# ACT's tables loaded ahead of the steps that wait, the first batch's bias added by VectorE, the input's second half issued after its first

### Which function is being tuned?

```
h = concatenate([tokenise(x, tok_W), txt])            # 4 x 1056 x 64
qkv = layernorm(layernorm(h)) @ qkv_w + qkv_b         # the bias of the change
attn = softmax(q @ k.T + rel_bias) * scale            # Exp
h = h + layernorm(attn @ v @ proj_w + proj_b)
y = layernorm(h)
x1 = y + causal_softmax_attention(rmsnorm(y)) @ wo.T  # Exp
probs = softmax(rmsnorm(x1) @ router_w.T)             # Exp; the two best experts
out = x1 + sum_e weight_e * (silu(f @ w1[e].T) * (f @ w3[e].T)) @ w2[e].T   # Silu
return h + out
```

### Which lines change?

There are three parts. On ACT, `router` no longer asks for Silu except in the last batch; in the passes before that the request stands in front of the wait in `aosplit1`. The request for Exp moves from behind the last `up` to just ahead of the first exponential of the second attention. For batch 0, `qkv` no longer gets its bias from a third matmul: DVE adds it in the instruction that copies the result out of PSUM, the sum of the two bias terms is formed with the weights (`wa`), and the rest of the bias preparation (`wb`) moves behind `split1`; two steps of `relq` move by one or two places. On SP, the loads of the second half of `x` for batch 0 are issued only when the first half has landed, and so every later issue of that queue comes behind this wait.

```diff
 TOK_AT = [0, 16, 30]
 X_AT = [0, 2, 4, 5, 11, 12, 14, 17, 18, 20, 22, 24, 27, 30, 33]
 NEXT_AT = [19, 21, 25, 28, 30, 32, 32, 35, 39, 43]
-BIAS_AT = [2, 3, 5, 6, 8]
+BIAS_AT = [2, 3, 8, 7, 8]
 WEIGHTS_AT = [2, 3, 4, 5, 7, 8, 10, 12, 13, 14]
 TAIL_AT = [3, 9, 13, 17, 23, 29]
 FIRST_AT = [38, 39, 40]
...
 
             v = A["x"][b].rearrange("c (u j q) v -> j c u (q v)", j=2, q=HALF)
             for g in range(2):
+                if b == g - 1:
+                    sp.wait_ge(s_xload[0], 32)
                 for j in range(2):
                     sp.dma_start(xs[64 * j:64 * j + 64, 8 * g:8 * g + 8, :, :].rearrange("p u q v -> p u (q v)"),
                                  v[j][:, 8 * g:8 * g + 8, :]).then_inc(s_xload[g], 16)
...
 
                     for part in range(2):
                         taken(pe, turned, b, part)
-                    if name == "qkv1" and b == k == 0:
-                        pe.wait_ge(s_wcast, 2)
+                    if name == "qkv1" and k == 0 and b < 2:
+                        pe.wait_ge(s_wcast, 2 + b)
                     if name == "qkv2" and b == k == 0:
                         pe.wait_ge(s_lo, 1)
                     o, _ = job(name, b, k)
...
                         w = tokens(i)
                         dst = o[0:w, n * cols:(n + 1) * cols]
                         nc.tensor.matmul(dst, ht[:, P * i:P * i + w], w_hi, start=True, stop=False)
-                        if name == "qkv1":
+                        if name == "qkv1" and b >= 1:
                             nc.tensor.matmul(dst, ones[0:REST + 1, 0:w], bias2[:, :], start=False, stop=False)
                         last = nc.tensor.matmul(dst, ht[:, P * i:P * i + w], w_lo, start=False, stop=True)
                     last.then_inc(s_job, 1)
...
                     nc.scalar.activation(pt[0:kw, g % PT_RING, 0:m * w], bank[plan.exp_bank[g]][0:kw, 0:m * w], ACT.Exp,
                                          scale=scale_).then_inc(s_exp, 1)
 
+                def E2(b, i, h, n):
+                    if PLACE[i] == n == 0 and b >= 1:
+                        table(ACT.Exp)
+                    exponents(plan.exp["E2", b, i, h, n], a2_k(i)[n], P, float(HD) ** -0.5)
+
+                def aosplit1(b, _):
+                    if b >= 1:
+                        table(ACT.Silu)
+                    hi(ao_x, s_ao1, NT * (b + 1), hl_x, s_hi_x)
+
                 def T1(b, i):
                     w = tokens(i)
                     _, o, s = job("T1", b, i)
...
                 def router(b, _):
                     act.wait_ge(s_logit, 3 * b + 3)
                     nc.scalar.activation(gate_e[:, :, :], gate_l[:, :, :], ACT.Exp).then_inc(s_gexp, 1)
-                    if b == 0:
-                        act.wait_ge(s_const, 16)
-                    table(ACT.Silu)
+                    if b == B - 1:
+                        table(ACT.Silu)
 
                 def table(function):
 
...
                         act.wait_ge(s_u, m - 2)
                     nc.scalar.activation(silu[0:r, n % 3, 0:z - a], bank[2 * pair(n)][0:r, 0:z - a],
                                          ACT.Silu).then_inc(s_silu, 1)
-                    if n == 3 * NC - 1 and b + 1 < B:
-                        table(ACT.Exp)
 
                 steps = {
                     "tok": tok, "tokT": tokT, "qkv1": qkv1, "split1": split1, "stack1": stack1, "qkv2": qkv2, "split2": split2, "stack2": stack2,
...
                     "ln2b": square_proj,
                     "ln3b": lambda b, _: square(xc, s_cent, plan.count(("ln3a", b), CENTER), s_sq_x),
                     "ln1c": lambda b, _: hi(hn, s_gain_x, plan.count(("ln1c", b), GAIN_X), hl_x, s_hi_x),
-                    "aosplit1": lambda b, _: hi(ao_x, s_ao1, NT * (b + 1), hl_x, s_hi_x),
+                    "aosplit1": aosplit1,
                     "ystart": lambda b, _: hi(hn, s_gain_x, plan.count(("ln3c", b), GAIN_X), hl_y, s_hi_y),
                     "aosplit2": lambda b, _: hi(ao_y, s_ao2, NT * (b + 1), hl_y, s_hi_y),
                     "rmsb": lambda b, _: hi(hn_y, s_gain_y, b + 1, hl_y, s_hi_y),
...
                     "turn5": lambda b, _: turn("turn5", b, ht_m),
                     "E1": lambda b, i, n: exponents(plan.exp["E1", b, i, n], a1_k(i)[n], tokens(i), 1.0),
 
-                    "E2": lambda b, i, h, n: exponents(plan.exp["E2", b, i, h, n], a2_k(i)[n], P, float(HD) ** -0.5),
+                    "E2": E2,
                 }
                 load_weights()
+                act.wait_ge(s_const, 16)
                 for s in plan.order:
                     if s[0] in steps:
                         steps[s[0]](*s[1:])
...
                     nc.vector.tensor_scalar(wa_hi[:, 192:256], w_proj, mean, None, ALU.subtract).then_inc(s_wcast, 1)
                     dve.wait_ge(s_wcast, 1)
                     nc.vector.scalar_tensor_tensor(wa_lo[:, 0:192], w_qkv, gain1[:, :], wa_hi[:, 0:192], ALU.mult, ALU.subtract)
-                    nc.vector.scalar_tensor_tensor(wa_lo[:, 192:256], w_proj, mean, wa_hi[:, 192:256], ALU.subtract, ALU.subtract)
+                    nc.vector.scalar_tensor_tensor(wa_lo[:, 192:256], w_proj, mean, wa_hi[:, 192:256], ALU.subtract, ALU.subtract).then_inc(s_wcast, 1)
+                    dve.wait_ge(s_shift, 1)
+                    link(nc.vector.tensor_tensor(par[:, BQKV:BQKV + 192], par[:, BQKV:BQKV + 192], bank[4][:, 0:192], ALU.add))
 
                 def first_bias(b, _):
 
+
                     b_qkv, b_proj, mean = par[:, BQKV:BQKV + 192], par[:, BPROJ:BPROJ + C], stat8[:, 1:2]
-                    link(nc.vector.tensor_reduce(mean, b_proj, AX.X, ALU.add))
-                    link(nc.vector.tensor_scalar(mean, mean, 1.0 / C, None, ALU.mult))
-                    nc.vector.tensor_scalar(b_proj, b_proj, mean, None, ALU.subtract)
-                    dve.wait_ge(s_shift, 1)
-                    dve.wait_ge(s_zero, 1)
-                    link(nc.vector.tensor_tensor(b_qkv, b_qkv, bank[4][:, 0:192], ALU.add))
                     nc.vector.tensor_copy(bias2[0:1, :], b_qkv[0:1, :])
                     link(nc.vector.tensor_copy(bias2[REST:REST + 1, :], b_qkv[REST:REST + 1, :]))
                     nc.vector.tensor_tensor(bias2[REST:REST + 1, :], b_qkv[REST:REST + 1, :], bias2[REST:REST + 1, :],
                                             ALU.subtract).then_inc(s_wcast, 1)
+                    link(nc.vector.tensor_reduce(mean, b_proj, AX.X, ALU.add))
+                    link(nc.vector.tensor_scalar(mean, mean, 1.0 / C, None, ALU.mult))
+                    link(nc.vector.tensor_scalar(b_proj, b_proj, mean, None, ALU.subtract))
 
                 def relative_bias(b, _):
 
...
                     if b == 0:
                         o, _, s = job("qkv1", b, k)
                         n, w = (2, P) if k < 4 else (1, REST)
-                        nc.vector.tensor_copy(qkv[0:w, 2 * k:2 * k + n, :], o[0:w, 0:192 * n].rearrange("p (i n) -> p i n", n=192)).then_inc(s, 1)
+                        nc.vector.tensor_tensor(qkv[0:w, 2 * k:2 * k + n, :], o[0:w, 0:192 * n].rearrange("p (i n) -> p i n", n=192),
+                                                par_b(BQKV, 192, n, w), ALU.add).then_inc(s, 1)
 
                 def split1(b, _):
                     dve.wait_ge(s_qk_hi, 2 * b + 1)

```

### What did one profiled run look like?

The page is one execution under the profiler, slowest core; times in us unless marked ns, Lnnn a source line. Parts: engine busy times, 40 slices in busy tenths (PEclk is TensorE's granted clock), DMA queues, the critical chain, the costliest instruction groups (busy, mean ns, idle before and its releaser), DMA issues.

```text
span 846.2 us, 17515 instructions
## 1 busy us (share of the span) xinstructions
PE 678.6 (80%) x6962; PEld 501.5 (59%) x6979; DVE 486.3 (57%) x1205; ACT 355.5 (42%) x801; POOL 126.2 (15%) x240
## 2 busy tenths in 40 slices
PE   3579983778999688888999688877997788885697
PEld 2237853455777467655776467655786477563376
DVE  1633455556444488576444488576553787753666
ACT  0132334375532535545532536545534443363431
POOL 5300024001112121000112121000112140002000
PEclk9757995689998889999998889999996899997799
DMA  8820005000002200000000000000000000000000
GB/s 154 166 52 1 2 1 102 1 2 2 2 2 47 55 2 1 11 5 2 2 2 1 1 2 2 10 6 2 2 2 2 1 1 11 5 2 1 1 1 14
DMA packets 24094, 14.32 MB, mean 17 GB/s; under 512 B 14670, under 2 KB 23886, under 8 KB 24014
## 3 DMA queue, kind: packets, MB, share of 16 engines
q1 hardware_dynamic: 23176, 12.65, 7.5%
q10 hardware_dynamic: 838, 0.55, 0.4%
HBM read 12.11 MB, written 1.09 MB: 16 GB/s over the span
## 4 chain that ended last, share of the span: by engine, by line
PE 58%; DVE 18%; ACT 14%; issue 6%; POOL 2%; DMA 2%; SPq 0%; POOLq 0%; ACTq 0%; DVEq 0%
PE bank L749 8%; PE bank L893 7%; ACT pt L1051 6%; PE bank L838 5%; PE bank L612 4%; DVE hid L1603 4%; PE bank L875 3%; PE bank L819 3%; PE bank L729 3%; PE bank L876 3%; PE bank L778 3%; PE bank L735 2%; DVE gsum L1593 2%; PE bank L730 2%; PE bank L705 2%
## 5 line engine op out<-in xcount | busy, mean ns | idle before, releaser
L1436 DVE TENSOR_REDUCE pmax<-bank 128x1 f32<-128x512 f32 (+14 forms) x252 | 133.6, 541 | 107.8 <-PE bank L781 61.4
L1051 ACT ACTIVATE pt<-bank 128x512 f32<-128x512 f32 (+5 forms) x308 | 136.7, 484 | 126.0 <-PE bank L735 32.1
L893 PE MATMUL bank<-w2s,hid 128*128 128x128 f32 (+4 forms) x792 | 112.4, 288 | 0.4 <-DVE hid L1603 0.4
L875 PE MATMUL bank<-ht_m,wt_hi 128*128 128x384 bf16 (+3 forms) x264 | 87.6, 339 | 29.0 <-DVE hid L1603 28.5
L893 PEld LDWEIGHTS bank<-w2s,hid 128*128 128x128 f32 (+2 forms) x792 | 106.4, 198 | 6.9 <-issue 2.3
L749 PE MATMUL bank<-v,pt 128*128 128x65 f32 (+3 forms) x648 | 91.4, 286 | 14.4 <-ACT pt L1051 14.4
L1091 ACT ACTIVATE silu<-bank 128x384 f32<-128x384 f32 (+2 forms) x132 | 59.7, 463 | 93.7 <-PE bank L876 92.6
L749 PEld LDWEIGHTS bank<-v,pt 128*128 128x128 f32 (+3 forms) x648 | 81.1, 192 | 24.1 <-ACT pt L1051 13.6
L1603 DVE TENSOR_TENSOR hid<-bank,silu 128x384 f32<-128x384 f32 (+2 forms) x132 | 66.0, 519 | 43.3 <-ACT silu L1091 42.4
L876 PE MATMUL bank<-ht_m,wt_lo 128*128 128x384 bf16 (+3 forms) x264 | 86.5, 335 | 0.0
L819 PE MATMUL bank<-fqm,fk 128*128 128x128 bf16 x576 | 61.6, 221 | 17.0 <-ACT pt L1051 15.2
(11 more groups left out here) (260 smaller groups left out, 1247.4 us busy)
## 6 DMA issues: line engine op xcount, KB each, us to landing
xs<-in_x SPq DMA_DIRECT2D x16, 512.0 KB, 9.4
hid<-in_w SPq DMA_DIRECT2D x4, 320.0 KB
out_dram<-res SPq DMA_DIRECT2D x4, 192.0 KB, 3.1
pt<-bias_ext SPq DMA_DIRECT2D x1, 576.0 KB, 11.8
hid<-in_w SPq DMA_DIRECT2D x1, 340.0 KB, 7.3
hid<-in_tok_w SPq DMA_DIRECT2D x4, 72.0 KB
out_dram<-res SPq DMA_DIRECT2D x4, 64.0 KB, 1.7
const<-in_const ACTq DMA_DIRECT2D x1, 212.5 KB, 8.5
```

The source lines that it names most:

```text
L875: nc.tensor.matmul(dst, wt(wt_hi, first + c, r), ht_m[:, a:z], start=True, stop=False)
L893: last = nc.tensor.matmul(dst[0:w, C * e0:C * (e0 + ne)], hid[0:r, t % 2, c, q0:q0 + w], w2s[0:r, C * blk:C * (blk + ne)], start=(c == 0), ...
L1051: nc.scalar.activation(pt[0:kw, g % PT_RING, 0:m * w], bank[plan.exp_bank[g]][0:kw, 0:m * w], ACT.Exp, scale=scale_).then_inc(s_exp, 1)
L1436: nc.vector.tensor_reduce(parts[:, n:n + 1], bank[g % 2][0:w, 0:cols[1] - cols[0]], AX.X, ALU.max).then_inc(s_red, 1)
```

### How long did it take before?

| what | before |
|---|---|
| median time of 3 runs | 843.63 us (840.25 to 847.26) |
| the profiled execution: time, span | 847.97 us, 846.2 us |
| mean granted TensorE clock | 0.892 |
| PE busy | 678.6 us (80%) |
| DVE busy | 486.3 us (57%) |
| ACT busy | 355.5 us (42%) |
| chain that ended last | PE 58%, DVE 18%, ACT 14%, issue 6% |
| busy time of ACT's 14 table loads | 17.9 us |

### Faster or slower?

Change in run time: -2.7%.

The changed kernel takes 820.82 us (median of 4 runs, 819.11 to 822.68) against 843.23 us for the kernel before (4 runs, 840.25 to 847.26). The ratio is 0.9732, with a 95% interval of 0.9685 to 0.9778. That is 22.4 us less; 11.6 us were forecast, and the range ended at 825.5 us.

What follows compares the result with a forecast made beforehand. The prediction put the chain through ACT in three attention-to-experts passages, and through batch 0 alone at the start. It summed 843.6 - 11 (tables) - 2.5 (bias) + 2 (start) = 832 us, range 825.5 to 839 us.

Steps and rivals of the forecast that it cites:

- 20% was taken off: Three passages from attention to experts: 20% off the whole ACT gain for waits that then end on PE, leaving 11 us.
- The passage from router to experts: Router's exponential to first `up`: first Silu/Exp loads disappear, remaining Silu load hides in 2.93 us wait; 4.0 us a passage, 12 for three.
- The Exp load behind the last `up`: Behind the last `up`: 1.28 us load held up copies the chain takes; moved, mostly idle time; counted 0.5 us a passage.
- The bias by DVE: Batch 0: nine bias matmuls of 0.27 us leave the chain, the richer copy costs little; 2.5 us gained.
- a few tenths: Batch 0: DVE's preparation ends no longer last before the bias matmuls; a few tenths more gained.
- The input's second half behind a wait: Start: `rel` transfer issued an estimated 4 us later, with parameters and text; loss of 2 us, 0 to 4 open.
- the first tokens can begin earlier: Start, batch 0: the first tokens can begin earlier; no size given, and the gain at the start called doubtful.
- The granted clock: Case to the other side: PE, 80% busy, absorbs ACT gains at lower clock, a third of 11 us left; start loses 8; 845.5 us.

### Why was the prediction wrong in size?

The direction and the main mechanism were right; the sum, 11.6 us, is half of the measured 22.4 us. The main cause of the gain is the request for Silu that stood behind the router's exponential. With that request alone put back, the changed kernel takes 834.1 us instead of 820.8: 13.3 of the 22.4 us. Both table requests moved, and nothing else, gave 17.4 us, where the prediction had 11 us. Two steps failed in the main: 20% was taken off for waits that might end on PE, and the granted clock stood in the sum at nothing (some 4.6 us of the gain are left for it, not isolated). Two smaller terms, the Exp request and the bias, were also put too low.

**The passage from router to experts: 12 us, less 20% 9.6 us; measured 13.3.** The prediction summed Silu's load and use, the reload of Exp and the second load of Silu, 1.28 + 0.20 + 1.28 + 1.28 = 4.0 us in each of three passes, and let the remaining load hide in a wait of 2.93 us. This part held: the load sits in that wait, and the passage from the router's exponential to the first expert step (`up`) fell from 10.88 us to 6.31, 5.89 and 6.67 us. The step that failed is the 20% taken off because such waits might end on PE instead. No row stood behind it. In this stretch PE itself waited 3.41 us for the exponential behind the two loads (0.49 us after the change), so it had no work of its own to end the wait on; besides, PE's granted clock in the passage rose from 0.69, 0.69 and 0.54 to 0.74, 0.79 and 0.55, and the passages gained 0.2 to 1.0 us more than the loads themselves. The Trainium skill, in "ScalarE: Activation LUTs", section "What ACT_TABLE_LOAD costs", gives a load of about 1283 ns and a drain of about 1380 ns with it. The trace agrees with the load (1283 ns), and shows no drain here: the router's exponential ends at 275.32 us, the load starts at 275.34 us and ends at 276.62 us, and the next activation starts at 276.63 us.

**The Exp load behind the last `up`: 1.2 us; measured 2.2.** The prediction said that the load holds up copies which the chain takes, and counted 0.5 us a pass, less 20%. PE's wait for the copy `fq` is 1.20 us with the load and 0.30 us without: 0.90 us a pass, 2.7 us for three. With this load alone put back behind the last `up` the kernel took 823.0 us, 2.2 us more than the change, from medians whose four runs overlap; in its trace the three stretches from the last `up` to the first output of the second attention are 2.9 us longer. The row that gives the term is PE's wait, and the prediction had not read it.

**The bias by DVE: 2.5 us; measured about 4.1.** Nine matmuls at 0.27 us were counted rightly, and "a few tenths" for DVE's preparation that used to stand before them. From the transposes to the first use of `qkv` the time fell from 10.13 to 6.00 us. The nine matmuls are 2.4 us of this. The first product waited for the bias preparation until 40.26 us, 2.4 us behind the start of the transposes, and now waits for ACT's copy alone, 1.95 us behind it; one pair of `relq` matmuls, 0.64 us on the chain at 44.65 us, left its place between the products; and the product with `wa_lo`, which stood behind each bias matmul, holds the chain for 0.16 us and not 0.28 us, nine times. New gaps between the products take some of that back.

**The input's second half behind a wait: a loss of 2 us; measured 1.8.** The reason given, that the transfer for `rel` is issued later and `rel` stands ahead in DVE's order, is what the chain of the changed kernel shows (6.47 us of that transfer); with the tables put back as they were, it ran through the second half itself (6.99 us). The loss is the mean over five traces with the wait (transposes at 40.1 us) less the mean over three without (38.3 us), and no median shows it: with the wait alone taken out the kernel took 819.8 us, on another occasion than the change's 820.8 us. But the transfer for `rel` was issued 8.75 us later, not 4; and "the first tokens can begin earlier" was false: with the second half held back the first landed at 16.9 to 18.3 us, without it at 16.4 to 17.3 us.

**The granted clock: not in the sum.** It was considered only as what might eat the gain. It went the other way: its mean rose from 0.892 to 0.914. Since it is either 1.0 or 0.5 (2.4 or 1.2 GHz), the share of the span at 1.2 GHz is 2 x (1 - mean), which makes 183 us before and 141 us after. What that gives back in one place can be read directly: the 36 matmuls behind the last `up` take 5.91 us in the kernel before and 4.29 us after, 1.6 us in a pass. From the last `up` to the first output of the second attention the three passes took 72.7 us before and 64.9 us after. With the Exp load put back they took 67.8 us: of the 7.8 us, 2.9 us go with the load, and the other 4.9 us are the three falls that this execution did not have (3 x 1.6 us).

What makes these falls go stays open. Those meant here stand behind PE's wait of 1.20 us for the copy `fq`. Where the router's passage had its extra loads too, they occurred in five of six passes (three of three before, two of three with only the input and bias parts changed). Where the passage was free of them and the same wait of 1.20 us was kept, in none of three. With the extra loads back and the wait at 0.30 us, none stood there either, but one came 8 us behind the wait in one pass. And in one pass of the changed kernel the clock fell at this place ahead of the last `up`, with no wait on PE in the 6 us before. So the wait alone does not bring a fall each time. That the extra loads of the passage are needed as well would fit these counts, but each kernel has one trace, and executions of one kernel differ in clock: the two kernels with falls were traced at 847.97 us, where half of 20 other executions took 838.9 to 843.3 us, and at 840.0 us, the longest of ten, and the one with the same wait and no fall at 821.2 us, the shortest of four but for 0.01 us. That the falls simply come and go from one execution to the next is a rival that no run rules out.

The Trainium skill, in "TensorE: Matmul & The Clock Gate", section "HAM oscillation — how this bites in real kernels", describes matmuls that start at half clock because PE had waited before them, for transfers and longer than here. The five falls agree in part: the 36 matmuls behind the wait ran mostly at 0.50, but the four transposes right behind it still took 0.44 or 0.45 us, as they did with the clock at 1.0; and the three waits without a fall show that it can't be read from a single wait.

The rest of the gain, 22.4 less 13.3 and 2.2 for the two requests and 2.3 for the start (4.1 - 1.8), is 4.6 us. It fits three of these falls (3 x 1.6 us), but that assignment is argued from single traces, not isolated.

### What carries over to other kernels?

Where an engine's table or mode is switched, look for the switch right behind the last use before a wait, and ask which function the engine runs next in its own order: a request that is made early for a function still some steps off can cost two more loads, the reload included (here 1.28 us each, three times in the run). Move it to directly ahead of a wait of the same engine that is longer than the load, and price it from the chain without a discount, if the engine fed by it stands idle there. Read the idle time of the engine that waits, not only the length of the load that holds it, and when PE has waits of a microsecond in a stretch, compare equal groups of matmuls behind them: their length tells at which clock they ran. Before a difference of clock is put down to a change, look at the time and mean clock of several executions of both kernels, and at which of them was traced.

### What did the hardware show that was not expected?

- The same wait of 1.20 us on PE, at the same place of the program, was followed by a fall of the granted clock to 0.50 in five of six passes of two kernels, and in none of three of a third, in one traced execution of each; 36 equal matmuls took 5.91 or 4.29 us by it.
- Executions of the same kernel before fell into two sorts: 838.9 to 843.3 us at a mean granted clock of 0.899 or 0.901, and 845.5 us and more at 0.890 to 0.896, ten each.
- Removing 1 MB of competing input did not bring the first MB in sooner: it landed at 16.9 to 18.3 us with its second half held back, and at 16.4 to 17.3 us with both issued at once.
- With only the input and bias parts changed, stretches of the program that they leave untouched gained 5.4 us in the trace from pass 1 on, where the granted clock had been low. Whether the parts at the start brought this, or the execution that was traced, is not shown.
